# Attention block on one core: projections one place later, the second tile's sum in four pieces, the fourth step's maxima stored earlier

**Profiler page.** How to read it: one execution, slowest core, us unless ns; L and a number is a source line. 1 busy time by engine, 2 the same in 40 slices (tenths; PEclk the granted TensorE clock), 3 DMA queues, 4 the chain that set the end, 5 groups by cost and what they waited for, 6 DMA issues and landing times.

```text
span 4232.1 us, 62186 instructions
## 1 busy us (share of the span) xinstructions
PE 4140.7 (98%) x23200; PEld 2357.4 (56%) x23200; DVE 3269.5 (77%) x3333; ACT 2698.4 (64%) x4868; POOL 3674.8 (87%) x1609
## 2 busy tenths in 40 slices
PE   8999999999999999999999999999999999999996
PEld 5555555555555555555555555555555555555552
DVE  6777777877787777777777877777777778777774
ACT  4666666666666666666666666666666666666664
POOL 3988889888889888888888898888898888988886
PEclk8999999999999999999999999999999999999998
DMA  5323334334233233243332342332432323323321
GB/s 168 81 71 77 83 78 100 82 75 96 72 97 96 71 81 80 76 101 88 83 83 71 95 96 71 84 80 73 115 86 74 80 73 93 96 72 88 78 61 45
DMA packets 173197, 356.56 MB, mean 84 GB/s; under 512 B 32993, under 2 KB 72033, under 8 KB 172897
## 3 DMA queue, kind: packets, MB, share of 16 engines
q1 hardware_dynamic: 172896, 352.58, 33.9%
HBM read 77.21 MB, written 38.27 MB: 27 GB/s over the span
## 4 chain that ended last, share of the span: by engine, by line
PE 79%; DVE 10%; issue 5%; ACT 3%; POOL 2%; DMA 0%; SPq 0%; POOLq 0%; ACTq 0%; DVEq 0%
PE ps_s L666 22%; PE ps_m L681 20%; PE ps_o L694 18%; PE ps_x L759 7%; PE ps_x L740 5%; DVE row_neg L635 5%; PE ps_x L770 3%; ACT probs L512 3%; POOL sums L433 2%; DVE y L616 2%; PE ps_x L724 2%; DVE y L619 2%; PE ps_x L748 1%; DVE parts L549 1%; PE ps_x L718 1%
## 5 line engine op out<-in xcount | busy, mean ns | idle before, releaser
L433 POOL TENSOR_TENSOR sums<-sums,probs 128x1024 f32<-128x1024 f32 x1280 | 3008.4, 2388 | 6.6 <-ACT probs L512 6.6
L512 ACT ACTIVATE probs<-ps_s 128x512 f32<-128x512 f32 x4096 | 2288.9, 599 | 1070.4 <-PE ps_s L666 1058.1
L635 DVE TENSOR_REDUCE row_neg<-ps_m 128x1 f32<-128x1024 f32 x2048 | 2431.9, 1214 | 620.9 <-PE ps_m L681 617.6
L666 PE MATMUL ps_s<-q_stack,k_stack 98*128 98x512 f32 x4096 | 1566.9, 440 | 23.1 <-ACT probs L512 15.3
L681 PE MATMUL ps_m<-k_stack,q_stack 96*128 96x512 f32 x4096 | 1150.0, 399 | 8.5 <-DVE row_neg L635 8.3
L666 PEld LDWEIGHTS ps_s<-q_stack,k_stack 98*128 98x128 f32 x4096 | 733.8, 188 | 648.9 <-ACT probs L512 369.1
L433 POOL TENSOR_TENSOR sums<-probs 128x1024 f32<-128x1024 f32 x256 | 606.8, 2391 | 512.1 <-ACT probs L512 512.1
L694 PE MATMUL ps_o<-probs,v 128*32 128x512 f32 x8192 | 990.8, 601 | 0.0
L681 PEld LDWEIGHTS ps_m<-k_stack,q_stack 96*128 96x128 f32 x4096 | 765.3, 190 | 215.1 <-DVE row_neg L635 59.6
L694 PEld LDWEIGHTS ps_o<-probs,v 128*32 128x32 f32 x8192 | 214.4, 109 | 446.2 <-issue 423.3
L740 PE MATMUL ps_x<-attn,wo 128*128 128x512 f32 x500 | 256.5, 604 | 0.0
(11 more groups left out here) (102 smaller groups left out, 2063.8 us busy)
## 6 DMA issues: line engine op xcount, KB each, us to landing
q_stack<-parts SPq DMA_DIRECT2D x256, 256.0 KB, 4.1
k_stack<-parts SPq DMA_DIRECT2D x256, 256.0 KB, 4.4
scratch<-in_x SPq DMA_DIRECT2D x32, 1024.0 KB, 4.9
q_stack<-parts SPq DMA_DIRECT2D x256, 128.0 KB, 4.4
k_stack<-parts SPq DMA_DIRECT2D x256, 128.0 KB, 4.0
y<-in_x SPq DMA_DIRECT2D x32, 1024.0 KB, 5.0
scratch<-stat_q SPq DMA_DIRECT2D x256, 128.0 KB, 2.7
out_y<-y SPq DMA_DIRECT2D x32, 1024.0 KB, 4.0
```

The source lines that it names most:

```text
L433: pool.tensor_tensor(acc, first, probs[:, u % PRING, cols], ALU.add).then_inc(summed, 1)
L512: act.activation(probs[:, u % PRING, j * HALF:(j + 1) * HALF], ps_s[:, j % 2, :], ACT.Exp, scale=SCALE).then_inc(exp_done, 1)
L635: dve.tensor_reduce(row_neg[:, step % 2, c:c + 1], ps_m[:, c % 2, :], mybir.AxisListType.X, ALU.max, negate=True).then_inc(chunk_maxed, 1)
L666: pe.matmul(ps_s[:, j % 2, :], k_stack[0:ROWS, s // 2, j, t * P:(t + 1) * P], q_stack[0:ROWS, s // 2, s % 2, j, :], start=True, stop=True) ...
```

**Old kernel.**

| what | value |
|---|---|
| time, median of 3 runs | 4233.84 us (4231.6 to 4234.35) |
| profiled execution: its time, its span | 4233.85 us, 4232.1 us |
| granted TensorE clock, mean | 0.991 of full speed |
| TensorE matmul busy | 4140.7 us, 98% |
| GpSimd busy | 3674.8 us, 87% |
| VectorE busy | 3269.5 us, 77% |
| ScalarE busy | 2698.4 us, 64% |
| one pair, from step 3's row sum to the next one's (1999.65 to 2128.85 us) | 129.2 us |
| GpSimd's add of 128x1024, mean | 2.39 us |
| last DMA of a head's stack (128 KB), issue to landing, median | 4.0 us |

**Computes.**

```python
xa  = areas(x)                                   # (8, 4, 1024, 256)
qkv = einsum('balc,adc->bald', xa, W_in) + b_in
q, k, v = split(qkv)                             # 8 heads of 32
scores = einsum('balhd,bamhd->bahlm', q * 32 ** -0.5, k)
o = einsum('bahlm,bamhd->balhd', softmax(scores), v)
y = einsum('balc,adc->bald', o, W_out) + b_out + xa
out = (y - mean(y)) * rsqrt(var(y) + 1e-5) * gamma + beta
```

**Change tried.** Three things. The projections of the next pair change places: a values fill of one tile takes slot 7, and those of q and k begin at slot 9. GpSimd's first addition of a step (tile 1 to tile 0) is issued as four instructions of 128x512, each after one exponential, instead of two of 128x1024. The DMAs that put step 3's maxima into the stack are issued before the stacks of the next pair's third and fourth head, instead of behind them.

```diff
+ADDS = (KEYS - 2,) * STEPS
+PIECES = [4] + [2] * (KEYS - 3)
...
-    (6, END, "mean", 0, LAST), (7, END, "qk", 0, NEXT), (9, START, "rowsum", 0, CUR),
-    (9, END, "qk", 1, NEXT), (10, END, "var", 0, LAST), (11, END, "v", (0, 2), NEXT),
-    (13, START, "maxrow", 2, CUR), (13, END, "qk", 2, NEXT), (15, END, "qk", 3, NEXT),
-    (17, START, "rowsum", 1, CUR), (17, END, "v", (2, 2), NEXT), (19, END, "v", (4, 1), NEXT),
-    (21, START, "maxrow", 3, CUR), (21, END, "v", (5, 2), NEXT), (23, END, "qk", 4, NEXT),
-    (25, START, "rowsum", 2, CUR), (25, END, "qk", 5, NEXT), (27, END, "v", (7, 1), NEXT),
+    (6, END, "mean", 0, LAST), (7, END, "v", (0, 1), NEXT), (9, START, "rowsum", 0, CUR),
+    (9, END, "qk", 0, NEXT), (10, END, "var", 0, LAST), (11, END, "v", (1, 2), NEXT),
+    (13, START, "maxrow", 2, CUR), (13, END, "qk", 1, NEXT), (15, END, "qk", 2, NEXT),
+    (17, START, "rowsum", 1, CUR), (17, END, "qk", 3, NEXT), (19, END, "v", (3, 2), NEXT),
+    (21, START, "maxrow", 3, CUR), (21, END, "v", (5, 2), NEXT), (23, END, "v", (7, 1), NEXT),
+    (25, START, "rowsum", 2, CUR), (25, END, "qk", 4, NEXT), (27, END, "qk", 5, NEXT),
...
                     spread_stat()
+                if CUR in has:
+                    load_crows(turn, 3)
                 if NEXT in has:
                     for j in range(GH // 2, GH):
                         build_stack(0, j)
...
-                if CUR in has:
-                    load_crows(turn, 3)
...
-                    for o in range(2 * ADDS):
-                        t, h = o // 2 + 1, o % 2
-                        u = s * KEYS + t
-                        cols = slice(h * TILE // 2, (h + 1) * TILE // 2)
-                        acc = sums[:, s % 2, cols]
-                        pool.wait_ge(exp_done, p.at(N_E, GH * u + 2 * (h + 1)))
+                    for t in range(1, ADDS[s] + 1):
+                        u, pieces = s * KEYS + t, PIECES[t - 1]
+                        for h in range(pieces):
+                            cols = slice(h * TILE // pieces, (h + 1) * TILE // pieces)
+                            acc = sums[:, s % 2, cols]
+                            pool.wait_ge(exp_done, p.at(N_E, GH * u + GH // pieces * (h + 1)))
```

More of the change, by code:

```diff
@@ L29 @@
 SLOTS = STEPS * KEYS
-ADDS = KEYS - 2
+ADDS = (KEYS - 2,) * STEPS
+PIECES = [4] + [2] * (KEYS - 3)
 LEAD = 3
@@ L85, with added @@
 SPLIT_AT = {5: 1, 7: 2, 9: 3}
+def added(step, tile):
+    return sum(sum(PIECES[:n]) for n in ADDS[:step]) + sum(PIECES[:min(tile, ADDS[step])])
 def fills(has):
@@ L250, in build @@
         N_CHUNK = CHUNKS * STEPS
-        N_SUM = 2 * ADDS * STEPS
+        N_SUM = added(STEPS - 1, KEYS)
         def x_bank(turn, n):
@@ L423, in emit @@
                         root(turn)
-                    for o in range(2 * ADDS):
-                        t, h = o // 2 + 1, o % 2
-                        u = s * KEYS + t
-                        cols = slice(h * TILE // 2, (h + 1) * TILE // 2)
-                        acc = sums[:, s % 2, cols]
-                        pool.wait_ge(exp_done, p.at(N_E, GH * u + 2 * (h + 1)))
[L430 to L433, removed]
+                    for t in range(1, ADDS[s] + 1):
[4 more added lines that the diff above has]
+                            pool.wait_ge(exp_done, p.at(N_E, GH * u + GH // pieces * (h + 1)))
+                            first = probs[:, (u - 1) % PRING, cols] if t == 1 else acc
+                            if t > 1:
+                                pool.wait_ge(summed, p.at(N_SUM, added(s, t - 2) + PIECES[t - 2] // pieces * (h + 1)))
+                            pool.tensor_tensor(acc, first, probs[:, u % PRING, cols], ALU.add).then_inc(summed, 1)
             turns(emit)
@@ L507, in exps @@
                     act.wait_ge(pv_done, p.at(SLOTS, b + 1))
-                    if bt > ADDS:
+                    if bt > ADDS[bs]:
                         act.wait_ge(tail_used, p.at(STEPS, bs + 1))
                     else:
-                        act.wait_ge(summed, p.at(N_SUM, 2 * (bs * ADDS + max(bt, 1))))
+                        act.wait_ge(summed, p.at(N_SUM, added(bs, max(bt, 1)) if bs >= 0 else added(STEPS - 1, max(bt, 1)) - N_SUM))
                 act.activation(probs[:, u % PRING, j * HALF:(j + 1) * HALF], ps_s[:, j % 2, :], ACT.Exp,
@@ L715, in fill @@
                 if kind == "rowsum":
-                    for t in range(ADDS + 1, KEYS):
+                    for t in range(ADDS[i] + 1, KEYS):
                         for j in range(GH):
@@ L719, in fill @@
                                             probs[:, t % PRING, j * HALF:(j + 1) * HALF],
-                                            start=(t == ADDS + 1), stop=False, tile_position=(0, DH * j))
+                                            start=(t == ADDS[i] + 1), stop=False, tile_position=(0, DH * j))
                     ins.then_inc(tail_used, 1)
-                    pe.wait_ge(summed, pair.at(N_SUM, 2 * ADDS * (i + 1)))
+                    pe.wait_ge(summed, pair.at(N_SUM, added(i, KEYS)))
                     for j in range(GH):
```

**Predicted.** TensorE, busy for 98% of the span, was taken to bound the kernel. 0.35 + 0.3 + 0.3 + 0.2 = 1.15 us a pair, 35 us over 31 turns, about 31 us after friction: 4203 us, range 4186 to 4230.

**Effect.** About level: a run takes 0.33% less time than it did.

The changed kernel takes 4218.65 us (median of 7 runs, 4218.23 to 4221.37) against 4233.84 us. The ratio is 0.9967, 95% interval 0.9958 to 0.9977: 0.3% faster, clear of the noise, by 15 us where 31 us were forecast.

The account below looks back on a forecast made before the run.

Parts of the forecast that it names:

- stall at slot 10: Slot 10: the second half of its maxima starts 0.35 us late on VectorE; this stall should go, gaining 0.35 us.
- the moved matmul time: Slot 7 to slot 27: this matmul time is only moved; the sum holds no gain or loss for it.
- The two row sums: Steps 2 and 3: row sums waiting for GpSimd gain 0.3 us each, as its first add starts 0.54 us earlier.
- VectorE's and ScalarE's work that ends with GpSimd's last add: VectorE's rescaling and low part of x come earlier, and ScalarE behind them: an estimated 0.2 us.
- new friction: Slots 18 and 28: some loss, lowering the gain over 31 turns from 35 us to about 31 us.
- The stack of the first head: Its fourth transfer lands at 2080.7, needed at 2081.9 or 2082.5: in time by 1 to 2 us.

**Why the prediction had the source of the gain right and its size wrong.**

Times here are for one pair, whose 32 slots (one tile of 128 keys each) are named by number, unless a run's whole time is given. The main cause of the gain is the first addition in four pieces. With the pieces alone the kernel took 4220.21 us (ratio 0.9969), with the whole change 4218.65 us (0.9967); with the new places and the earlier DMAs alone it took 4226.87 us (0.9984). Two steps of the forecast, 4203 us, failed: it put 0.35 us on ending a stall at slot 10, which gave nothing, and it took the moved matmul time for free, which cost 0.46 us.

- **The two row sums would come 0.3 us earlier each.** Right in kind, somewhat large. GpSimd adds without a pause inside each step (it rests 3.0 us between steps 2 and 3), and with the pieces its first add of step 2 starts 0.49 us earlier (0.54 was forecast). The four pieces take 0.29 us longer than two adds, so each further instruction costs 0.14 us (0.1 was estimated), and the last add of step 2 ends 0.20 us earlier. Slots 17 to 24 became 0.19 us shorter, and stayed at 30.95 us when only the places changed. The row sum of step 3 lost its whole wait, 0.32 us, and slot 0, which follows it, became 0.34 us shorter; the pieces alone take 0.24 us off that slot and the places alone 0.34. Both halves of the change claimed the same wait.
- **VectorE's and ScalarE's work that ends with GpSimd's last add would come earlier, 0.2 us.** It gave 0.31 us, at slots 1 and 2, and for another reason, so that the size came near is luck: with the pieces alone these slots did not change. The low part of x reads two tensors in SBUF and then still ended 2.2 us behind GpSimd's last add, as before. It needed the 0.70 us that the projections now put in front of step 3's row sum: it is issued after GpSimd's last add instead of 0.78 us before its end. The rescaling at slot 24 gave nothing: it still waits for GpSimd's last add there, and slots 25 and 26 kept 3.82 and 4.54 us.
- **The stall at slot 10 should go, 0.35 us.** This step failed. VectorE's stall went, and slot 10 stayed at 5.22 us. ScalarE's second square held the slot's exponentials for as long. With that square cut short, slot 10 fell to 4.73 us in the changed kernel, and only to 5.12 us in the kernel before, where VectorE still held it. The row of a wait showed its size and not what it was worth; the square stood in the trace of the kernel before, at 2038.51.
- **The matmul time moved from slot 7 to slot 27 is only moved.** This failed too, by 0.46 us: slots 7 and 8 lost 0.35 us for 0.70 us of matmul taken out, and slots 27 and 28 gained 0.81 for 0.70 put in. The one-tile fill in slot 7 is shorter than ScalarE's last two exponentials of that slot, for which slot 8's scores wait, so 0.33 us came back at slot 8; cutting the exponentials to half their columns took 0.21 us of it away. Before, a one-tile fill at slot 27 had the same fault, and the change cures it there (slot 20 fell from 4.21 to 3.89 us as such a fill left slot 19). But VectorE's new low part in slot 28 makes the transposition of the maxima wait 0.40 us; that is read from the trace, and no run took this wait alone away. The prediction had "new friction" at slots 18 and 28 for some 4 us in all, 0.13 us a pair.
- **The stack of the first head would be in time by 1 to 2 us.** Right: it lands about 1.6 us early. Step 3's maxima, which the prediction does not mention, are in time only because their DMAs go ahead of the last two heads' stacks. With those DMAs back behind the stacks the kernel took 4423.22 us, 205 us more.

Added up: -0.19 and -0.34 at the row sums, -0.31 behind them, -0.35 + 0.81 for the moved matmul, and -0.04 elsewhere give -0.42 us, against -1.15 forecast before the friction.

What lies behind the waits for GpSimd: VectorE's first rescaling starts 2.95 us behind the start of slot 24's maxima matmuls (2084.94) where it was 3.60 us before, and yet ends 1.1 us behind GpSimd's last add in both kernels. The changed kernel's timeline at slot 24:

```profile
2080.00 9.40 POOL L441 TENSOR_TENSOR sums<-sums,probs 128x1024 f32<-128x1024 f32 x4
...
2087.89 3.73 DVE L627 TENSOR_TENSOR y<-y,scratch 128x1024 f32<-128x1024 f32 x2
...
2090.52 1.25 ACT L501 ACTIVATE y<-y,gb 128x1024 f32<-128x1024 f32 x1 [3.13 <-DVE y L627]
```

The four adds end at 2089.40. The two rescalings take 3.73 us together, where two such operations took 2.35 us with GpSimd at rest (the centrings, 2025.61), and the first ends just before 2090.52, that is 1.1 us behind GpSimd. The Trainium skill, "SBUF — State Buffer", section "Who interferes with whom", has it that a VectorE instruction with two inputs in SBUF contends with a GpSimd instruction that reads SBUF. The trace agrees: the first rescaling, issued 1.5 us before GpSimd's last add ended, took 2.6 us instead of 1.2.

**What to carry to other kernels.**

A wait of one engine is worth its length only if no other engine holds the same place; look at what each of the others does there before a gain is booked. Matmul time moved between stages is free only if each stage is still held by TensorE: here a fill shorter than ScalarE's share of the slot gave back half of what was taken out. When one engine works through a stage without a pause, start its chain earlier by smaller first pieces; work moved about inside the stage changes nothing (30.95 us with the fills in either order).

**What the runs showed of the hardware.**

- A wait of TensorE of 5.5 us in each pair cost more than itself: the granted clock was at 0.50, the 1.2 GHz level, for the 3.9 us behind it, and the slot behind took 8.34 us instead of 6.33 (half speed for 3.9 us loses about 1.95, an estimate from these figures). The slot after that was 0.45 us shorter, so a pair lost 6.7 us. The Trainium skill, "TensorE: Matmul & The Clock Gate", section "Part 1: The HAM clock gate (the "warmup" mystery)", has two levels for this gate, 1.2 and 2.4 GHz; the stretches at 1.00 and 0.50 agree.
- A VectorE add-type instruction of 128x1024 with two inputs in SBUF takes 1.22 us while GpSimd rests. Issued 0.53, 0.78, 1.07 and 1.51 us before the end of a GpSimd add it took 1.61, 1.86, 2.15 and 2.59 us (means over 28 pairs: the low part of x with the pieces alone and before, the rescaling before and in the changed kernel). Each time it ended 1.1 us behind that add.
- Four of GpSimd's additions of 128x512 in a row take 5.03 us, two of 128x1024 4.74 us in the mean: 0.14 us for each further instruction.
